# Mixture-of-experts stage of a GNN layer: four slots instead of two for raw expert weights and gathered token rows

### Which function is being tuned?

```python
    def _L0_gnn_ref(H, W, bias, edge_row, edge_col, edge_val):
        N_NODES = 2048
        HW = H @ W
        msgs = edge_val[:, None] * HW[edge_col]
        out = jax.ops.segment_sum(msgs, edge_row, num_segments=N_NODES)
        out = out + bias
        return jax.nn.relu(out)

    def _L0_ffn_ref(x, gate_w, w1, w3, w2, sw1, sw3, sw2):
        E = 64
        K = 2
        D = 512
        H = 256
        NSH = 2
        ROUTE_SCALE = 2.5
        CAP = 1024
        STD = 0.02
        bs, slen, d = x.shape
        xf = x.reshape(-1, d)
        logits = xf @ gate_w.T
        scores = jax.nn.sigmoid(logits.astype(jnp.float32))
        top_scores, top_idx = jax.lax.top_k(scores, K)
        top_scores = top_scores / (top_scores.sum(-1, keepdims=True) + 1e-20)
        top_scores = top_scores * ROUTE_SCALE
        flat_e = top_idx.reshape(-1)
        x_pairs = jnp.repeat(xf, K, axis=0)
        oh = jax.nn.one_hot(flat_e, E, dtype=jnp.int32)
        pos = jnp.take_along_axis(jnp.cumsum(oh, axis=0), flat_e[:, None], axis=1)[:, 0] - 1
        buf = jnp.zeros((E, CAP, d), dtype=xf.dtype).at[flat_e, pos].set(x_pairs, mode='drop')
        h = jax.nn.silu(jnp.einsum('ecd,edh->ech', buf, w1)) * jnp.einsum('ecd,edh->ech', buf, w3)
        y = jnp.einsum('ech,ehd->ecd', h, w2)
        valid = (pos < CAP)[:, None]
        y_pairs = jnp.where(valid, y[flat_e, jnp.minimum(pos, CAP - 1)], 0.0)
        routed = (y_pairs.reshape(-1, K, d) * top_scores[..., None].astype(xf.dtype)).sum(axis=1)
        shared = jax.nn.silu(xf @ sw1) * (xf @ sw3) @ sw2
        return (shared + routed).reshape(bs, slen, d)
    x = x + _L0_gnn_ref(_layernorm(x, axis=-1), L0_gnn_W, L0_gnn_bias, src, dst, edge_weight)
    x = x + _L0_ffn_ref(_layernorm(x, axis=-1)[None], L0_ffn_gate_w, L0_ffn_w1, L0_ffn_w3, L0_ffn_w2, L0_ffn_sw1, L0_ffn_sw3, L0_ffn_sw2)[0]
    return x
```

### What does the change do?

Raw expert weights get four slots (tile number modulo 4): `work`, `scan` and two parts of the gathered-row ring's region, `rows`. Gathered token rows get four slots in that region as well, in place of two in `hwb`. Split weights, result rows and PSUM keep two. SyncE loads the weights of tiles 0 and 1 as soon as the places are free, those of tiles 2 and 3 after `tables`, and each later tile's three transfers together, four tiles ahead. All loops over the tiles make turns of four tiles. GpSimd's unrolled part is 60 tiles instead of 62, and its staged loop makes one turn of four tiles instead of one of two. The order of gather and scatter on GpSimd (`Y_LAG`) is unchanged.

```diff
--- before.py
+++ after.py
@@ -52,7 +52,8 @@
 NOWHERE = 128
 YROWS = N * TOPK
 SKIP = 1 << 14
-PLAIN_TILES = EXPERTS - 2
+DEEP = 4
+PLAIN_TILES = EXPERTS - DEEP
 Y_LAG = 4
 
 
...
@@ -196,7 +197,10 @@
         sw_raw_flat = raw[:, 1:4].rearrange("p a k n -> p (a k n)")
         sw_hi_flat, sw_lo_flat = (t[:].rearrange("p a k n -> p (a k n)") for t in (sw_hi, sw_lo))
 
-        w_raw = [t[:, 0:KD * 2 * H + KH * D] for t in (scan, work)]
+        raw_flat = raw[:].rearrange("p a k n -> p (a k n)")
+        w_all = KD * 2 * H + KH * D
+        w_raw = [work[:, 0:w_all], scan[:, 0:w_all], raw_flat[:, 0:w_all], raw_flat[:, w_all:2 * w_all]]
+        xg = raw_flat[:, 2 * w_all:].rearrange("p (s n) -> p s n", s=DEEP)
         w13_raw = [w[:, 0:KD * 2 * H].rearrange("p (m k n) -> p m k n", m=2, k=KD) for w in w_raw]
         w2_raw = [w[:, KD * 2 * H:].rearrange("p (k n) -> p k n", k=KH) for w in w_raw]
 
...
@@ -339,34 +343,38 @@
                     pair_landed((2 * q + j) // PAIRS_RING, (2 * q + j) % PAIRS_RING)
                 if q >= FREE_LAG:
                     quad_released(q - FREE_LAG)
-            sp.wait_ge(experts_known, 1)
-            middle = sp.value_load(groups[0:1, 0:1], min_val=EXPERTS // 2 - 2, max_val=MAX_TILES // 2 - 2)
-
-            def expert(b, c):
-                return bass.ds(sp.value_load(texp_row[0:1, bass.ds(b + c, 1)], min_val=0, max_val=EXPERTS - 1), 1)
-
-            def load13(b, c):
-                s, e = c % 2, expert(b, c)
+            def load13(b, c, e):
+                s = c % DEEP
                 sp.wait_ge(w13l, b + (c + 1))
                 for m, w in enumerate((w1, w3)):
                     sp.dma_start(w13_raw[s][:, m], w[e].rearrange("a (p k) n -> p (a k) n", p=P)).then_inc(w13_loaded[s], 16)
 
-            def load2(b, c):
-                s, e = c % 2, expert(b, c)
+            def load2(b, c, e):
+                s = c % DEEP
                 sp.wait_ge(w2l, b + (c + 1))
                 sp.dma_start(w2_raw[s], w2[e].rearrange("a (p k) n -> p (a k) n", p=P)).then_inc(w2_loaded[s], 16)
 
-            load13(0, 0)
-            with sp.Fori(0, middle + 1) as g:
-                for c in range(1, 3):
-                    load13(2 * g, c)
-                    load2(2 * g, c - 1)
-            rest = 2 * middle + 2
-            load13(rest, 1)
-            load2(rest, 0)
-            load2(rest, 1)
+            def expert(b, c):
+                return bass.ds(sp.value_load(texp_row[0:1, bass.ds(b + c, 1)], min_val=0, max_val=EXPERTS - 1), 1)
+
+            load13(0, 0, bass.ds(0, 1))
+            load2(0, 0, bass.ds(0, 1))
+            sp.wait_ge(pairs_oh, 1)
+            load13(0, 1, bass.ds(1, 1))
+            load2(0, 1, bass.ds(1, 1))
+            sp.wait_ge(experts_known, 1)
+            middle = sp.value_load(groups[0:1, 0:1], min_val=EXPERTS // DEEP - 1, max_val=MAX_TILES // DEEP - 1)
+            sp.wait_ge(tables, 1)
+            for t in range(2, DEEP):
+                load13(0, t, bass.ds(t, 1))
+                load2(0, t, bass.ds(t, 1))
+            with sp.Fori(0, middle) as g:
+                for c in range(DEEP, 2 * DEEP):
+                    e = expert(DEEP * g, c)
+                    load13(DEEP * g, c, e)
+                    load2(DEEP * g, c, e)
             for s in range(2):
-                sp.wait_ge(ys_stored[s], 16 * middle + 32)
+                sp.wait_ge(ys_stored[s], 32 * middle + 32)
             for t in range(TILES):
                 sp.dma_start(yg[t], ys_dram.rearrange("(t p k) n -> t p k n", p=P, k=TOPK)[t]).then_inc(yg_in[t], 16)
             with sp.Fori(0, TILES) as t:
@@ -435,7 +443,7 @@
             pool.wait_ge(tables, 1)
             pool.wait_ge(xn2_stored, 16 * TILES)
             def x_gather(s, index):
-                pool.indirect_dma_start(hwb[:, s], None, xn_dram, bass.IndirectOffsetOnAxis(index, 0),
+                pool.indirect_dma_start(xg[:, s], None, xn_dram, bass.IndirectOffsetOnAxis(index, 0),
                                         bounds_check=N - 1, oob_is_err=False).then_inc(xg_in[s], 16)
 
             def y_scatter(s, index):
@@ -445,26 +453,26 @@
             def y_scatter_late(i, c):
 
                 s = c % 2
-                pool.wait_ge(ey_evac, 2 * i + (PLAIN_TILES - Y_LAG + 3 + c))
-                pool.tensor_copy(stage[:, 2 + s:3 + s], y_rows[:, bass.ds(2 * i + (PLAIN_TILES - Y_LAG + c), 1)]
+                pool.wait_ge(ey_evac, DEEP * i + (PLAIN_TILES - Y_LAG + 3 + c))
+                pool.tensor_copy(stage[:, DEEP + c:DEEP + c + 1], y_rows[:, bass.ds(DEEP * i + (PLAIN_TILES - Y_LAG + c), 1)]
                                  ).then_inc(ystaged, 1)
-                pool.wait_ge(ystaged, 2 * i + (c + 1))
+                pool.wait_ge(ystaged, DEEP * i + (c + 1))
                 hold(pool)
-                y_scatter(s, stage[:, 2 + s:3 + s])
+                y_scatter(s, stage[:, DEEP + c:DEEP + c + 1])
 
             for t in range(PLAIN_TILES):
                 pool.wait_ge(ext_ready, t + 1)
-                x_gather(t % 2, x_rows[:, t:t + 1])
+                x_gather(t % DEEP, x_rows[:, t:t + 1])
                 if t >= Y_LAG:
                     pool.wait_ge(ey_evac, t - Y_LAG + 3)
                     y_scatter(t % 2, y_rows[:, t - Y_LAG:t - Y_LAG + 1])
-            late = pool.value_load(groups[0:1, 1:2], min_val=1, max_val=(MAX_TILES - PLAIN_TILES) // 2)
+            late = pool.value_load(groups[0:1, 1:2], min_val=1, max_val=(MAX_TILES - PLAIN_TILES) // DEEP)
             with pool.Fori(0, late) as i:
-                for s in range(2):
-                    pool.wait_ge(ext_ready, 2 * i + (PLAIN_TILES + s + 1))
-                    pool.tensor_copy(stage[:, s:s + 1], x_rows[:, bass.ds(2 * i + (PLAIN_TILES + s), 1)]
+                for s in range(DEEP):
+                    pool.wait_ge(ext_ready, DEEP * i + (PLAIN_TILES + s + 1))
+                    pool.tensor_copy(stage[:, s:s + 1], x_rows[:, bass.ds(DEEP * i + (PLAIN_TILES + s), 1)]
                                      ).then_inc(xstaged, 1)
-                    pool.wait_ge(xstaged, 2 * i + (s + 1))
+                    pool.wait_ge(xstaged, DEEP * i + (s + 1))
                     hold(pool)
                     x_gather(s, stage[:, s:s + 1])
                     y_scatter_late(i, s)
...
             pe.wait_ge(tables, 1)
-            middle = pe.value_load(groups[0:1, 0:1], min_val=EXPERTS // 2 - 2, max_val=MAX_TILES // 2 - 2)
+            middle = pe.value_load(groups[0:1, 0:1], min_val=EXPERTS // DEEP - 1, max_val=MAX_TILES // DEEP - 1)
 
             def x_transpose(b, c):
                 s = c % 2
-                pe.wait_ge(xg_in[s], b * 8 + (c - s) * 8 + 16)
+                d = c % DEEP
+                pe.wait_ge(xg_in[d], b * 4 + (c - d) * 4 + 16)
                 for k in range(KD):
-                    last = pe.transpose(psum[:, s, P * k:P * (k + 1)], rows4(hwb[:, s], k, KD), ident[:])
+                    last = pe.transpose(psum[:, s, P * k:P * (k + 1)], rows4(xg[:, d], k, KD), ident[:])
                 last.then_inc(ext_ready, 1)
...
@@ -675,9 +684,9 @@
             x_transpose(0, 0)
             step(0, 0, before=False)
             with pe.Fori(0, middle) as g:
-                step(2 * g, 1)
-                step(2 * g, 2)
-            rest = 2 * middle
+                for c in range(1, DEEP + 1):
+                    step(DEEP * g, c)
+            rest = DEEP * middle
             step(rest, 1)
             step(rest, 2)
...
             act.wait_ge(experts_known, 1)
-            middle = act.value_load(groups[0:1, 0:1], min_val=EXPERTS // 2 - 2, max_val=MAX_TILES // 2 - 2)
+            middle = act.value_load(groups[0:1, 0:1], min_val=EXPERTS // DEEP - 1, max_val=MAX_TILES // DEEP - 1)
 
             def split13(b, c):
                 s = c % 2
-                act.wait_ge(w13_loaded[s], b * 16 + (c - s) * 16 + 32)
+                d = c % DEEP
+                act.wait_ge(w13_loaded[d], b * 8 + (c - d) * 8 + 32)
                 act.wait_ge(h13_ready, b + (c + 1))
-                nc.scalar.copy(w13_hi[s], w_raw[s][:, 0:KD * 2 * H]).then_inc(w13h, 1)
+                nc.scalar.copy(w13_hi[s], w_raw[d][:, 0:KD * 2 * H]).then_inc(w13h, 1)
 
             def split2(b, c):
                 s = c % 2
-                act.wait_ge(w2_loaded[s], b * 8 + (c - s) * 8 + 16)
+                d = c % DEEP
+                act.wait_ge(w2_loaded[d], b * 4 + (c - d) * 4 + 16)
                 act.wait_ge(ey_ready, b + (c + 1))
-                nc.scalar.copy(w2_hi[s], w_raw[s][:, KD * 2 * H:]).then_inc(w2h, 1)
+                nc.scalar.copy(w2_hi[s], w_raw[d][:, KD * 2 * H:]).then_inc(w2h, 1)
 
...
-            v.sem_inc(w13l, 2)
-            v.sem_inc(w2l, 2)
+            v.sem_inc(w13l, DEEP)
+            v.sem_inc(w2l, DEEP)
...
 
-            sr(v.tensor_scalar(x_small[:, 7, 0:1], t_end[:, EXPERTS - 1:EXPERTS], 1.0, None, ALU.add))
```

(51 more changed lines are left out.)

### Where does the old version spend its time?

How to read it: one execution, slowest core, us unless ns; L and a number is a source line. 1 busy time by engine, 2 the same in 40 slices (tenths; PEclk the granted TensorE clock), 3 DMA queues, 4 the chain that set the end, 5 groups by cost and what they waited for, 6 DMA issues and landing times.

```text
span 1092.2 us, 18434 instructions
## 1 busy us (share of the span) xinstructions
PE 920.1 (84%) x3644; PEld 633.4 (58%) x3646; DVE 837.2 (77%) x1756; ACT 543.0 (50%) x953; POOL 608.2 (56%) x526
## 2 busy tenths in 40 slices
PE   2099999259999999999999974699999999999950
PEld 0056665126666666666666652477777777777730
DVE  7988889247877777777767669688888888888847
ACT  0077888222433333333333211387787787778830
POOL 1377777577776756666664000365556665555630
PEclk8589999689999999999999975799999999999985
DMA  9265111177776756666664002599998999999939
GB/s 343 81 121 148 54 40 31 48 202 212 212 205 178 205 159 177 180 177 180 177 178 125 19 0 96 196 332 326 327 335 320 338 323 339 327 329 329 329 136 385
DMA packets 83404, 224.45 MB, mean 205 GB/s; under 512 B 18127, under 2 KB 27215, under 8 KB 82866
## 3 DMA queue, kind: packets, MB, share of 16 engines
q1 hardware_dynamic: 44466, 131.61, 34.4%
q0 software_dynamic: 34304, 84.18, 26.0%
q10 hardware_dynamic: 4608, 8.39, 2.4%
HBM read 202.38 MB, written 38.50 MB: 221 GB/s over the span
## 4 chain that ended last, share of the span: by engine, by line
PE 46%; DVE 15%; POOL 14%; DMA 10%; issue 8%; ACT 5%; DVEq 0%; SPq 0%; ACTq 0%; POOLq 0%
PE psum L602 12%; POOL sort_dram L411 11%; PE psum L271 7%; PE psum L273 7%; PE psum L272 7%; ACT sw_hi L793 4%; DVE sw_lo L1194 4%; DMA scratch<-xn_dram,rec 4%; PE psum L598 4%; PE psum L599 3%; DMA scan<-in_L_ffn_w_dram 3%; PE psum L635 2%; POOL rows L432 1%; DMA rows<-in_L_ffn_w_dram 1%; POOL ys_dram L442 1%
## 5 line engine op out<-in xcount | busy, mean ns | idle before, releaser
L432 POOL DMA_INDIRECT rows<-hw_dram,scan x256 | 261.6, 1022 | 124.8 <-issue 76.1
L759 ACT ACTIVATE gw_hi<-rows,scan x158 | 110.8, 720 | 260.0 <-PE psum L599 229.5
L271 PE MATMUL psum<-sw_hi,xt_hi 128*128 128x512 f32 x448 | 187.3, 418 | 2.1 <-DVE acc L1051 2.1
L273 PE MATMUL psum<-sw_lo,xt_hi 128*128 128x512 f32 x448 | 179.7, 401 | 0.0
L272 PE MATMUL psum<-sw_hi,xt_lo 128*128 128x512 f32 x448 | 179.4, 400 | 0.0
L438 POOL DMA_INDIRECT scratch<-xn_dram,rec x62 | 107.9, 1740 | 123.5 <-DVEq L1186 96.1
L411 POOL DMA_INDIRECT sort_dram<-rec,rows x112 | 125.6, 1122 | 69.1 <-DVEq L925 35.3
L602 PE MATMUL psum<-rows,row_w 128*128 x316 | 163.1, 598 | 0.0
L442 POOL DMA_INDIRECT ys_dram<-scratch,rec x58 | 87.1, 1502 | 117.2 <-ACT scratch L822 102.5
L1027 DVE SCALAR_TENSOR_TENSOR gw_lo<-rows,scan,gw_hi x158 | 118.5, 750 | 35.2 <-issue 18.7
L598 PE MATMUL psum<-gw_hi,row_oh 128*128 x158 | 103.7, 656 | 13.6 <-DVE gw_lo L1027 13.6
(11 more groups left out here) (253 smaller groups left out, 1809.8 us busy)
## 6 DMA issues: line engine op xcount, KB each, us to landing
scan<-in_L_ffn_w_dram SPq DMA_DIRECT2D x96, 512.0 KB, 5.4
rows<-in_L_ffn_w_dram SPq DMA_DIRECT2D x96, 512.0 KB, 5.5
ys_dram<-zeros SPq DMA_DIRECT2D x4, 2048.0 KB, 12.3
rows<-ys_dram SPq DMA_DIRECT2D x12, 512.0 KB, 8.6
acc<-in_x_dram SPq DMA_DIRECT2D x1, 4096.0 KB, 14.6
hw_dram<-scratch ACTq DMA_DIRECT2D x16, 256.0 KB
rows<-hw_dram,scan POOLq DMA_INDIRECT x256, 3.7
xn_dram<-scratch ACTq DMA_DIRECT2D x16, 256.0 KB
```

The costliest lines, as they stand in the source:

```text
L271: pe.matmul(o, a_hi, b_hi, start=first, stop=False)
L273: return pe.matmul(o, a_hi, b_lo, start=False, stop=last)
L432: pool.indirect_dma_start(ring[:, PAIR * j + r], None, hw_dram, bass.IndirectOffsetOnAxis(sdst[:, t:t + 1], 0)).then_inc(gathered[j], 16)
L759: nc.scalar.activation(g_hi[:, bass.ds(((q + b) % 2) * 2 + s, 1), :], ring[:, bass.ds((q % QUADS_RING) * QUAD + 2 * s, 1), :], ACT.Copy, s ...
```

### What were the times without the change?

| what | value |
|---|---|
| time, median of 3 runs | 1103.49 us (1095.7 to 1103.81) |
| the profiled execution | 1094.0 us, span 1092.2 us |
| mean granted TensorE clock | 0.924 |
| busy: PE, DVE, ACT, POOL | 84%, 77%, 50%, 56% |
| start of the transposes of the first and of the last expert tile (L635) | 690.7 us, 1041.7 us |
| 800 to 900 us: PE, DVE, ACT, POOL busy; clock; DMA share | 95.94, 84.63, 79.72, 58.68 us; 1.00; 0.91 |
| 680 to 700 us: PE busy; clock; DMA share | 10.99 us; 0.54; 0.47 |
| 1020 to 1050 us: PE busy; DMA share | 28.02 us; 0.64 |

### What did the forecast say?

TensorE 95% busy at full clock and DMA 91% leave a step little room; only TensorE stalls can be removed. Terms -1 - 1.5 + 1.5 + 3 = +2 us, likeliest 1104 us, range 1095 to 1112.

### Did it help?

New time over old: 0.9935, so faster.

The changed kernel takes 1095.86 us (median of 20 runs, 1093.61 to 1098.97) against 1103.55 us before (median of 20 runs, 1095.7 to 1107.64). The ratio is 0.9935, 95% interval [0.9921, 0.9949]: 7.7 us less, where 1104 us and no change were forecast. The runs also lie closer together: they spread over 5.4 us instead of 11.9 us.

The account below looks back on a forecast made before the run.

Parts of the forecast that it names:

- deeper weight slots find no such stall: Expert stretch: ScalarE waits only 3.5 us in all for weights of one slot, so four weight slots remove no TensorE stall.
- The step of 5.6 us: Experts, about 690 to 1050 us: time from transpose to transpose, 5.6 us, said to have little room.
- DMA 91%: Expert stretch: DMA busy 91% and TensorE 95%, so a step has little room and only TensorE stalls can be removed.
- The gather slots: GpSimd's gathers: four slots bring none forward, as gather and scatter issue in order; late gathers, 5.7 us, mostly stay.
- the later gathers: TensorE's waits for gathered rows after the first two, 5.7 us in all: 1 us taken off.
- The loops: Loops over the expert tiles: half as many turns take off perhaps 1.5 us, an estimate.
- The start: Start of the experts: 3 MB of weights for tiles 2 and 3 issued with the first gathers; second gather 1.5 us later.
- The staged tiles: GpSimd's staged loop at the end, four tiles rather than two: 5 us lost, about 2 given back, so 3 us added.

Follow-up runs that it names:

- second trace: The kernel before, run again with no edit for another trace: 1107.32 us against 1106.44 us, ratio 0.9987; the profiled execution took 1112.82 us.

### Why was the prediction wrong?

The main cause of the gain is that a transfer of expert weights no longer has to fit between two uses of the same slot. With the weight slots alone put back to two, the changed kernel took 1108.42 us against 1106.44 us of the kernel before (ratio 1.0013 [0.998, 1.0045]); with the gather slots alone put back it took 1096.73 us (0.9903 [0.987, 0.9936]); the full change has 0.9935.

**The step that failed: "deeper weight slots find no such stall".** The prediction read 3.5 us of ScalarE waiting for the weights of one slot (4.3 us for both) and put the worth of deeper weight slots at nothing. The runs show 9 and 14 us in its place: 1.0013 less 0.9935 of some 1106 us for putting the weight slots back in the changed kernel, and 1.0031 less 0.9903 for putting them back where the gather slots already were (each with 4 to 5 us either way). The readings were right for the execution that was profiled, but that one was unusual: it took 1094.0 us where the median was 1103.55 us and the fastest of 20 timed runs took 1095.7 us. The table of times gave the warning: 9 us between the profiled time and the median, more than the effect in question. The forecast took the stalls from the execution of 1094.0 us and the time from the median. And even for that execution nothing was too low: the changed kernel's step is 0.11 us shorter, 5.4 us over 52 steps.

All traces side by side: ScalarE's waits for weights between 720 and 1035 us, and the mean step from the 5th to the 57th expert tile, by the starts of the transposes.

| kernel of the trace | this execution, us | waits for weights, us | step, us |
|---|---|---|---|
| before, first trace | 1094.0 | 4.3 | 5.57 |
| before, second trace | 1112.8 | 17.9 | 5.71 |
| changed, weight slots put back to two | 1110.8 | 17.3 | 5.70 |
| changed, weight and gather slots put back | 1112.9 | 16.3 | 5.73 |
| before, half of the down weights left out | 1097.7 | 0.5 | 5.52 |
| changed | 1095.7 | none | 5.46 |
| changed, gather slots put back to two | 1100.8 | none | 5.48 |
| changed, eight staged tiles | 1102.7 | none | 5.49 |

Every trace with four weight slots has no such wait and a step of 5.46 to 5.49 us, whatever else is changed. Those of the three kernels with two slots and all bytes have 5.57 to 5.73 us.

**The sum that was not made.** How much time a weight transfer has can be worked out from the kernel before. A slot comes round every two steps, 2 x 5.57 = 11.1 us. In that time VectorE subtracts (2.3 us), the transfers run, and ScalarE casts (1.9 us), one after the other. That leaves 6.9 us for the transfers, from slot free to data there. In the second trace the 15 transfers on the chain took 6.0 to 8.1 us, counted from some 0.6 us after the slot was free, and with one of them a slot took 13.0 us from one issue to the next. So two slots are just enough when transfers are quick and too few when they are not; a late one delays the cast and the subtraction, and with them the next transfer, since the three make a loop. Four slots give the same loop four steps, 22 us, and in the trace after no weight cast waits for a DMA. The transfers themselves did not become quicker: the median from issue to landing is 5.8 to 6.0 us after, and 5.4 to 5.8 us in the two traces before. The step of 5.6 us was in the prediction, but it was set against the engines' busy time and not against this loop.

**Nearly full DMA engines are the other half.** With half of each down-weight transfer left out, and two slots as before, DMA busy fell from 90% to 83%, ScalarE waited 0.5 us in all, and the kernel took 1098.49 us against 1108.96 us (0.9923 [0.9889, 0.9958]), about the net gain of the whole change. The prediction saw "DMA 91%" and took it as a sign of little room, but the changed kernel runs with its DMA engines 93 to 95% busy in the same stretch. Less traffic makes the transfers shorter (median 4.7 us), so that they fit the two steps; more slots make room for the longer ones. The Trainium skill, DMA: Bandwidth & Descriptors, section Where 436 GB/s comes from, gives some 358 GB/s as the limit of a core for transfers between HBM and SBUF; the expert stretch, at 336 to 339 GB/s after the change, lies 5 to 6% under it, but the end of the same trace runs at 387 GB/s, so this case doesn't show it to be the limit. What sets how quick a given execution's transfers are was not found.

**The gather slots: right.** The prediction said that four of them bring no gather forward, since GpSimd issues in order and each gather follows at once on the scatter before it. The wait ahead of a gather is 17.7 us in 58 times both before and after, and going back to two slots cost nothing. The 1 us that the prediction took off for the later gathers did not come: without the first two, TensorE waits 5.7 us for gathered rows in both traces.

**The loops: not measured by themselves.** The prediction took 1.5 us off for half as many loop turns, and no row or run shows this term. With both kinds of slots put back and all else of the change kept, the kernel was 3.4 us slower than before (ratio 1.0031 [1.0001, 1.0062]); the prediction's terms for what is left there, the loops and the staged tiles, add up to -1.5 + 3 = +1.5 us, which lies inside that interval of 0.1 to 6.9 us; so would +3 us, with nothing for the loops.

**The start: right in size.** It was forecast 1.5 us later, because the loads of tiles 2 and 3 are issued together with the first gathers. From the first gather to the second transposes it became 8.9 us from 7.1 us. The traces with four weight slots have 8.9 to 9.5 us, those with two 7.1 to 7.5 us. It is the first gather that comes late, and not the second as forecast: TensorE waits 9.9 us for it instead of 5.9 us, and then 1.0 us instead of 3.1 us for the second.

**The staged tiles: right in size, roughly.** 3 us were forecast for two more of them. With four more still, TensorE waited 9.9 us for staged gathers instead of 2.9 us and the ratio rose to 0.9983 from 0.9935, about 1.3 us a tile and so 2.7 us for two, with an uncertainty of more than half of that. The turns of the staged loop took 5.8 to 9.5 us, where 8.0 us were charged for each. So of the 9 to 14 us of the weight slots the changed kernel keeps 7.7 us, with some 3 us lost again to the staged tiles; the later start is already counted in.

### What carries over to other kernels?

For each buffer write down the loop that it closes (free, transfer, first use, last use, free) and compare its length, with the slowest transfer and not the median one, with slots times step; here the median transfer, 5.4 to 5.8 us, fitted into the 6.9 us and the longest, up to 8.1 us, did not, and more slots paid though the first trace showed hardly a wait. Before a profile is read for stalls, set its own time beside the timed runs: here a profile at the short end of the spread showed 4.3 us of a stall that came to 17.9 us at its long end. More slots for a transfer whose issue waits for something else, as the gathers here, give nothing.

### What was not expected of the hardware?

A kernel that is the same in every instruction differed by 19 us from one execution to another on one chip (1093.67 to 1112.82 us), while with four weight slots the range over 20 runs was 5.4 us. The waits for weights are not all of it: with half of the down weights left out and two slots, they were gone from the trace, and ten runs still ranged over 14.1 us. At the end, where result rows are read back and the output is stored, the core moved 387 GB/s in the last 24 us of the changed kernel, reads and writes together; this is over the 358 GB/s for a core that the Trainium skill, DMA: Bandwidth & Descriptors, gives in the section named above, and here the measurement decides:

```profile
1070.00:1094.00 24.00, 0.00 (x0) 0.00 (x0) 16.06 (x25) 0.00 (x0) 0.00 (x0) 0.50 0.99 387
```

GpSimd stands still several times in its unrolled gathers and scatters, ahead of a scatter, with nothing in the trace that it waited for. The longest pause, late in the unrolled part, is 4.3 to 4.9 us and stands in all traces but that of the kernel with 56 unrolled tiles, where a scatter of the staged loop starts 3.50 us after its index copy instead of the usual 0.9 us. Shorter ones, of 2.0 to 3.5 us, recur at 742 to 747 us (not in every trace), 810 to 816 us and 920 to 930 us. After the longest one the next gather can come late to TensorE, as in the changed kernel:

```profile
1009.05 1.13 POOL L450 DMA_INDIRECT ys_dram<-scratch,rec  x1 [4.55 <-issue]
```

```profile
1018.24 1.13 PE L644 MATMUL psum<-ident,rows 128*128 128x128 f32 x4 [2.80 <-DMA rows<-xn_dram,rec]
```

In the second trace of the kernel before TensorE waits 3.78 us there, in the first not at all. The cause of the pauses was not tried.
